# Second attention: masked score and row maximum in one VectorE operation per head, and the stage written out without loops

## The chip, the core and the metric

The kernel runs on one core of a Trainium2 chip. The metric is device time in microseconds, the median of three runs. Where one execution was profiled, its own time and the span of its trace stand beside it.

## What is computed

A two-layer gated block over x of 16 batches, 128 tokens and 256 channels. Each layer is a normalised cross attention to a context of 128 rows and then a mixture of experts, each added to x with a gate. The change is in the second layer's attention, 16 heads of 16 channels, whose q and output projections are quantised to 8 bits in effect:

```python
q = _w8a8_linear(x, wq, bq).reshape(B, N, H, D).transpose(0, 2, 1, 3)
k = (cond @ wk.T + bk).reshape(B, L, H, D).transpose(0, 2, 1, 3)
scores = jnp.einsum('bhnd,bhld->bhnl', q, k) * inv_sqrt_d + mask[:, None]
attn = jax.nn.softmax(scores, axis=-1)
o = jnp.einsum('bhnl,bhld->bhnd', attn, v)
return _w8a8_linear(o, wo, bo)
```

Here inv_sqrt_d is 1/sqrt(16) = 0.25, and the mask is one 128 by 128 tile per batch, shared by the heads.

## The kernel before

The kernel runs in stages, each a block in which every engine has its own written-out queue of instructions and waits on counters of the others; all engines meet between blocks. The second attention (`attention1`, L786) is one of them. Before it comes the first expert stage (`experts`, L1299), which at its end also prepares constants for this attention: the scales of the quantised weights `swb` (L1738) and the gated output bias `gbo` (L1839). After it comes the second expert stage.

In `attention1` a batch is 128 tokens on the 128 partitions. Every engine starts with a lead-in for the first batches and then runs `step(b)` for the 16 batches through `all_batches` (L62): a loop of three turns over four batches written out, and the last four batches behind it. A step works on several batches at once. The orders are fixed by hand:

- TensorE (L1255): transposes the inputs of batch b+4, scores of chunks 0 and 1 of batch b+3 (a chunk is four heads, one PSUM bank of 128x512), transpose of o for b, projections of q, k and v for b+4, scores of chunks 2 and 3, `transpose_qo` for b, `transpose_q` for b+4, then `weigh` for b+1 (L1242): transposes of E by chunk (L1193) with the weighted values (L1205) in two halves, and the output projection of b between them. Scores of a chunk wait until the chunk two before it has been masked (L1182).
- VectorE (L1120): `score` chunks 0 and 1 of b+3, `quantise` of b (L1072, seven operations), `scale_q` (L1023) and `bias_kv` (L1032) of b+4, `score` chunks 2 and 3 of b+3 with the maximum, `finish` of b (L1095), `collect` of b+1 (L1063, a reciprocal L1066 and the copy of o). `mask_scores` (L1047) takes a chunk of scores out of PSUM in one operation, times 0.25 plus mask, into S (L1054). `maxima` (L1058) waits for all four chunks and takes the negated maximum of 16 heads in one reduction (L1061), which frees ScalarE's exponents and SP's next loads by `max_ready`.
- ScalarE (L979): 16 exponents of b+2, one per head with the negated maximum as bias and the sum as accumulator (L950), `evacuate_inputs` of b+4 after the first eight, `evacuate_qo` of b, `evacuate_q` of b+4, and the four evacuations of transposed E of b+1 (L959). The exponents of a batch also wait for the reciprocal of the batch before (L948).
- GpSimd (L901): spreads the keys of b+4 by head (L891) and adds the result of b to x. SP (L863): loads context and mask of b+4 once the maximum of b is there.

Of the kernel before, what the change touches and what calls it, by code (L numbers as in the profile page):

```python
# [11 lines left out]
ACT = mybir.ActivationFunctionType  # L12
# [3 lines left out]
P = 128  # L16
# [18 lines left out]

H1, HD1 = 16, 16
QEPS = 1e-8
ROUND = 1.5 * 2.0 ** 23


# [30 lines left out]
def all_batches_first_apart(engine, body):  # L71

    for u in range(U):
        body(Batch(0, u))
    with engine.Fori(1, NB // U - 1) as t:
        for u in range(U):
            body(Batch(t, u))
    for u in range(U):
        body(Batch(NB // U - 1, u))


class Memory:
# [703 lines left out]
def attention1(nc, a, keep):  # L786

    with ExitStack() as ctx:
# [49 lines left out]
        t_done, xt_ready, q_proj, q_scaled, q_biased, qT_done, qT_ready = m.sems(  # L838
            "t_done xt_ready q_proj q_scaled q_biased qT_done qT_ready")
        kv_proj, k_biased, v_ready, k_spread = m.sems("kv_proj k_biased v_ready k_spread")  # L840
        scored, masked, max_ready, exp_done = m.sems("scored masked max_ready exp_done")
        e_T, eT_ready, av_done, den_inv, o_ready, o_T = m.sems("e_T eT_ready av_done den_inv o_ready o_T")
        o_step, qo_ready, qo_T, qoT_ready, out_proj, y_scaled, y_biased, x_added = m.sems(
            "o_step qo_ready qo_T qoT_ready out_proj y_scaled y_biased x_added")
# [9 lines left out]
        @block.sync  # L854
        def _(sp):
            def load_inputs(b):
                sp.dma_start(ctxT[:, b.u], a["ctxT"][b.j].rearrange("(k p) t -> p k t", p=P)).then_inc(ctx_loaded[b.u], 16)
                sp.dma_start(maskb[:, b.u, :], a["mask1"][b.j]).then_inc(mask_loaded[b.u], 16)

            for u in range(U):  # L860
                load_inputs(Batch(0, u))

            def step(b):  # L863
                if not b.ahead(U).known_past(NB):
                    sp.wait_ge(max_ready, b.after(1, 1))
                    load_inputs(b.ahead(U))

            all_batches(sp, step)

        @block.gpsimd  # L870
        def _(pool):
            layernorm_gpsimd(nc, pool, veps, rstd, minus_half, s_const, s_veps, s_rstd)

            nc.gpsimd.memset(headmask[:], 1.0).then_inc(padded, 1)
            nc.gpsimd.memset(vpad[:].rearrange("p u h d -> p (u h d)"), 0.0).then_inc(padded, 1)
            pool.wait_ge(padded, 2)
            nc.gpsimd.affine_select(out=headmask[:], in_=headmask[:], compare_op=ALU.is_ge, fill=0.0, base=0,
                                    pattern=[[-HD1, 8]], channel_multiplier=1).then_inc(padded, 1)
            pool.wait_ge(padded, 3)
            nc.gpsimd.affine_select(out=headmask[:], in_=headmask[:], compare_op=ALU.is_ge, fill=0.0, base=HD1 - 1,  # L880
                                    pattern=[[HD1, 8]], channel_multiplier=-1).then_inc(padded2, 1)
            pool.wait_ge(padded2, 1)

            def spread(b):

                v = b.u % 2
                pool.wait_ge(k_biased, b.after(1, 1))
                if not known_first(b, 2):
                    pool.wait_ge(scored, b.after(4, -4))
                for k in range(KT):  # L890
                    last = nc.gpsimd.tensor_tensor(kexp[:, v, 8 * k:8 * k + 8, :],  # L891
                                                   kT[:, k:k + 1, :].broadcast_to([P, 8, P]),
                                                   headmask[:].unsqueeze(2).broadcast_to([P, 8, P]), ALU.mult)
                last.then_inc(k_spread, 1)

            pool.sem_inc(y_biased, Y_FREE)
            pool.sem_inc(x_added, ADD_FREE)
            for u in range(U):
                spread(Batch(0, u))

            def step(b):  # L901
                if not b.ahead(4).known_past(NB):
                    spread(b.ahead(4))

                pool.wait_ge(y_scaled, b.after(1, PSF_FREE + 1))
                pool.wait_ge(x_added, b.after(1, ADD_FREE))
                nc.gpsimd.tensor_tensor(y2[:], y1[:, b.u % 2, :], gbo[:], ALU.add).then_inc(y_biased, 1)
                pool.wait_ge(y_biased, b.after(1, Y_FREE + 1))
                xj = keep.x[:, b.j, :]
                nc.gpsimd.tensor_tensor(xj, xj, y2[:], ALU.add).then_inc(x_added, 1)  # L910

            all_batches(pool, step)
            pool.wait_ge(x_added, NB + ADD_FREE)

        @block.scalar
        def _(act):
# [25 lines left out]
            def exponents(b, c):  # L942
                v = b.u % 2
                if c == 0:
                    act.wait_ge(max_ready, b.after(1, 1))
                    if not known_first(b, 2):
                        act.wait_ge(e_T, b.after(4, -4))
                        act.wait_ge(den_inv, b.after(1, -1))  # L948
                for h in range(4 * c, 4 * c + 4):
                    last = nc.scalar.activation(E[:, v, h, :], S[:, v, h, :], ACT.Exp, bias=nmax[:, v, h:h + 1],  # L950
                                                accum_out=den[:, v, h:h + 1])
                if c == 3:
                    last.then_inc(exp_done, 1)
# [36 lines left out]
                    if more[1]:  # L990
                        evacuate_e(b.ahead(1), c)

            all_batches(act, step)

        @block.vector
        def _(dve):
# [50 lines left out]
            def mask_scores(b, c):  # L1047
                v = b.u % 2
                if c == 0:
                    dve.wait_ge(mask_loaded[b.u], b.t * 16 + 16)  # L1050
                    if not known_first(b, 2):
                        dve.wait_ge(exp_done, b.after(1, -1))
                dve.wait_ge(scored, b.after(4, c + 1))
                nc.vector.scalar_tensor_tensor(S[:, v, 4 * c:4 * c + 4, :], psS[c % 2][:], 1.0 / np.sqrt(HD1).item(),  # L1054
                                               maskb[:, b.u:b.u + 1, :].broadcast_to([P, 4, P]), ALU.mult, ALU.add)\
                    .then_inc(masked, 1)

            def maxima(b):  # L1058
                v = b.u % 2
                dve.wait_ge(masked, b.after(4, 4))  # L1060
                nc.vector.tensor_reduce(nmax[:, v, :], S[:, v], AX.X, ALU.max, negate=True).then_inc(max_ready, 1)  # L1061

            def collect(b):  # L1063
                v = b.u % 2
# [40 lines left out]
            def score(b, chunks):  # L1105
                for c in chunks:
                    mask_scores(b, c)
                if 3 in chunks:
                    maxima(b)

            for b, scored_b in ((b0, None), (b1, b0), (b2, b1), (b3, b2)):
                scale_q(b)
# [18 lines left out]
                if not n1.known_past(NB):  # L1131
                    collect(n1)

            all_batches(dve, step)

        @block.tensor
        def _(pe):
# [136 lines left out]
                else:  # L1274
                    project_out(b)

            all_batches(pe, step)


class Experts:  # L1280
# [275 lines left out]
def run_tiles(nc, keep, cfg, out):  # L1556
# [6 lines left out]
    with ExitStack() as ctx:  # L1563
# [86 lines left out]
        def _(act):  # L1650
# [81 lines left out]
            if not cfg.biased:  # L1732
# [2 lines left out]
                    nc.scalar.activation(keep.qwT[:, i], banks[i][:, 0:D].bitcast(BF16).rearrange("p (k d) -> p k d", k=KT), ACT.Copy)  # L1735
                act.wait_ge(sw_spread, 2)
                for i in range(2):
                    last = nc.scalar.activation(keep.swb[:, i, :], banks[2 + i][:, 0:D], ACT.Copy)  # L1738
                last.then_inc(swb_ready, 1)
            act.wait_ge(share_step, 3)  # L1740
            joined.scale_last(act)
# [2 lines left out]
        def _(dve):  # L1744
# [78 lines left out]
            if not cfg.biased:  # L1823
# [13 lines left out]
                dve.wait_ge(w_step, 4)  # L1837
                nc.vector.tensor_scalar(qw[:], w[:], -127.0, None, ALU.max).then_inc(qw_ready, 1)
                nc.vector.tensor_scalar(keep.gbo[:], keep.bob[:], keep.gate[:, 1:2], None, ALU.mult)  # L1839
            dve.wait_ge(share_step, 3)  # L1840
            joined.add_scaled(dve)
            if not cfg.biased:
# [262 lines left out]
```

## Time and profile before

| | us |
|---|---|
| median of 3 runs | 1119.79 |
| lowest and highest | 1119.43, 1120.23 |
| profiled execution, its own time | 1119.77 |
| span of its trace | 1118.0 |
| VectorE busy in the span | 778.4 (70%) |
| TensorE busy in the span | 803.5 (72%) |
| ScalarE busy in the span | 559.7 (50%) |

In the trace TensorE is PE, its loads of weights PEld, VectorE DVE, ScalarE ACT, GpSimd POOL and SyncE SP. A line of the timeline has the start in us from the span's start, how long the instruction or the run of like instructions lasted, the engine, the line of the kernel, the operation, what it writes and reads (names without buffer numbers, a_ for this attention, L_ for the experts), how many, and in brackets the idle time of the engine before it with what ended it. Ends of matmuls are modelled. PEclk is the granted clock of TensorE as a share of full speed.

### The profile page before, as it was taken

The numbers are of one execution on the slowest core, as the hardware profiler recorded it, in microseconds if no ns is written. First come the engines' busy times: TensorE is split into PE (matmuls) and PEld (weight loads), VectorE is DVE, ScalarE is ACT, GpSimd is POOL, SyncE is SP. The second block draws the span as 40 slices with busy tenths as digits, with TensorE's granted clock in tenths as the row PEclk, the third lists the DMA queues.
The fourth block names the chain that finished last, engine by engine and source line by source line (L and its number), as shares of the span: only waits on it lengthen the run. The fifth ranks groups of instructions, "written<-read, shape, count | busy, mean of one in ns | idle before, by whom it ended". The sixth has DMA issues, their size and how long they took to land. (4 is left out here: it accounts for less than half of the span.)

```text
span 1118.0 us, 22011 instructions
## 1 busy us (share of the span) xinstructions
PE 803.5 (72%) x6146; PEld 542.9 (49%) x6147; DVE 778.4 (70%) x2011; ACT 559.7 (50%) x1471; POOL 509.8 (46%) x590
## 2 busy tenths in 40 slices
PE   1588888888862876630668888866339999999950
PEld 1223333332361654420335555546218999999940
DVE  7888878888159221165758888745886878888858
ACT  2046666666722433333277887852125656565532
POOL 5623344440022677753314535412145666666634
PEclk9569999999955899965789999965559999999985
DMA  7846656653052333361000000003922222222339
GB/s 238 181 94 130 138 117 133 125 121 68 3 188 59 94 102 99 102 194 38 7 15 15 21 14 14 1 1 114 411 93 67 92 91 87 91 89 89 86 121 301
DMA packets 107016, 113.06 MB, mean 101 GB/s; under 512 B 10704, under 2 KB 97632, under 8 KB 106208
## 3 DMA queue, kind: packets, MB, share of 16 engines
q1 hardware_dynamic: 91056, 76.46, 24.6%
q0 software_dynamic: 12288, 33.57, 9.8%
q10 hardware_dynamic: 3616, 2.36, 1.0%
q8 instruction: 25, 0.41, 0.2%
q14 instruction: 31, 0.25, 0.1%
HBM read 76.12 MB, written 36.24 MB: 100 GB/s over the span
## 5 line engine op out<-in xcount | busy, mean ns | idle before, releaser
L547 DVE TENSOR_REDUCE a_nm<-a_psA 128x2 f32<-128x512 f32 x256 | 167.8, 686 | 41.4 <-PE a_psA L645 39.2
L491 ACT ACTIVATE a_E<-a_psB 128x512 f32<-128x512 f32 x256 | 146.1, 597 | 91.6 <-PE a_psB L680 67.2
L1867 PE MATMUL L_t_psG<-L_t_xT,L_t_wtile 128*128 128x128 f32 x1280 | 160.2, 279 | 1.8 <-ACT L_t_xT L1659 1.5
L1867 PEld LDWEIGHTS L_t_psG<-L_t_xT,L_t_wtile 128*128 128x128 f32 x1280 | 154.7, 194 | 13.9 <-issue 10.0
L1630 POOL DMA_INDIRECT L_results<-L_t_y,L_target x128 | 127.6, 997 | 72.0 <-DVE L_t_y L1797 53.2
L1624 POOL DMA_INDIRECT L_t_x<-L_normed,L_source x128 | 124.6, 973 | 58.8 <-PE L_t_psX L1855 33.3
L680 PE MATMUL a_psB<-a_qstk,a_kstk 60*128 60x256 bf16 x512 | 97.1, 283 | 30.6 <-DMA a_kstk<-a_stack 11.9
L891 POOL TENSOR_TENSOR a_kexp<-a_kT,a_headmask 128x1024 f32<-128x1024 f32 x32 | 60.0, 1897 | 110.5 <-DVE a_kT L1037 84.1
L645 PE MATMUL a_psA<-a_kstk,a_qstk 60*128 60x256 bf16 x512 | 105.3, 301 | 5.9 <-DVE a_nm L547 3.3
L950 ACT ACTIVATE a_E<-a_S,a_nmax 128x128 f32<-128x128 f32 x256 | 98.7, 389 | 2.5 <-DVE a_rden L1066 2.5
L1686 ACT ACTIVATE L_t_wtile<-L_wup 128x1024 f32 x80 | 83.5, 1045 | 23.5 <-issue 14.1
L696 PE MATMUL a_psND<-a_E,a_vpad 128*32 128x256 f32 x1024 | 85.5, 408 | 0.1
L680 PEld LDWEIGHTS a_psB<-a_qstk,a_kstk 60*128 60x128 bf16 x512 | 31.4, 95 | 111.1 <-issue 42.2
L1890 PE MATMUL L_t_psY<-L_wdown,L_t_h 128*128 x320 | 82.5, 380 | 1.2 <-DVE L_t_y L1797 1.1
L1770 DVE TENSOR_TENSOR L_t_biased<-L_t_psG,L_up_bias 128x512 f32<-128x512 f32 x80 | 55.3, 691 | 34.1 <-PE L_t_psG L1867 33.0
L1762 DVE TENSOR_TENSOR L_t_glu<-L_t_psG,L_t_sig 128x96 f32<-128x96 f32 x48 | 12.3, 257 | 89.5 <-ACT L_t_sig L1671 89.5
L1183 PE MATMUL a_psS<-a_kexp,a_qT 128*128 128x512 f32 x128 | 67.3, 651 | 8.2 <-DVE a_S L1054 7.9
L1659 ACT ACTIVATE L_t_xT<-L_t_psX 128x256 f32<-128x256 f32 x128 | 48.6, 380 | 45.3 <-PE L_t_psX L1855 45.2
L1855 PE MATMUL L_t_psX<-ident,L_t_x 128*128 128x128 f32 x256 | 51.9, 286 | 17.8 <-DMA L_t_x<-L_normed,L_source 17.3
L1671 ACT ACTIVATE L_t_sig<-L_t_gate 128x256 f32<-128x256 f32 x80 | 33.4, 417 | 55.7 <-DVE L_t_gate L1774 55.7
L1890 PEld LDWEIGHTS L_t_psY<-L_wdown,L_t_h 128*128 128x128 f32 x320 | 54.6, 190 | 6.1 <-issue 2.0
L1054 DVE SCALAR_TENSOR_TENSOR a_S<-a_psS,a_maskb 128x512 f32<-128x512 f32 x64 | 42.8, 686 | 19.7 <-PE a_psS L1183 19.6
(243 smaller groups left out, 1691.3 us busy)
## 6 DMA issues: line engine op xcount, KB each, us to landing
L_t_rows<-L_results SPq DMA_DIRECT2D x24, 512.0 KB, 4.7
a_stack<-a_hi SPq DMA_DIRECT2D x32, 192.0 KB, 2.4
a_qstk<-a_stack SPq DMA_DIRECT2D x32, 192.0 KB
a_kstk<-a_stack SPq DMA_DIRECT2D x32, 192.0 KB
a_stack<-a_mid SPq DMA_DIRECT2D x32, 128.0 KB, 2.2
L_normed<-L_r_xn SPq DMA_DIRECT2D x2, 2048.0 KB, 8.9
L_wdown<-in_L_down SPq DMA_DIRECT2D x1, 4096.0 KB, 34.9
L_wup<-in_L_up SPq DMA_DIRECT2D x1, 3072.0 KB, 17.8
```

The costliest lines, as they stand in the source:

```text
L491: nc.scalar.activation(E[:, c % 8], psB[c % 2][:], ACT.Exp, scale=SCALE0).then_inc(b_exp, 1)
L547: nc.vector.tensor_reduce(nm[:, v, tt, 4 * k + e:4 * k + e + 3:2], psA[c % 2][:], AX.X, ALU.max, negate=True).then_inc(a_max, 1)
L645: done = nc.tensor.matmul(psA[c % 2][:, x, :], qstk[r, b.u, p, tt * P:tt * P + P], kstk[r, b.u, p, :], start=True, stop=True)
L680: done = nc.tensor.matmul(psB[c % 2][:, st, :], kstk[r, b.u, h // 2, st * P:st * P + P], qstk[r, b.u, h // 2, :], start=True, stop=True)
L696: last = nc.tensor.matmul(psND[v][32 * i:32 * i + 32, q // 2, :], vpad[:, b.u, st, head(4 * q + i), :], E[:, (4 * q + i) % 8, st, :], star ...
L950: last = nc.scalar.activation(E[:, v, h, :], S[:, v, h, :], ACT.Exp, bias=nmax[:, v, h:h + 1], accum_out=den[:, v, h:h + 1])
L1183: nc.tensor.matmul(psS[c % 2][:], qT[:, v, c // 2, :], kexp[:, v, 4 * c:4 * c + 4, :], start=True, stop=True).then_inc(scored, 1)
L1624: nc.gpsimd.indirect_dma_start(x[:, n % XB, :], None, cfg.normed, bass.IndirectOffsetOnAxis(ap=cfg.source[:, n:n + 1], axis=0))\
L1630: nc.gpsimd.indirect_dma_start(cfg.results, bass.IndirectOffsetOnAxis(ap=cfg.target[:, n:n + 1], axis=0), y[:, n % XB, :], None).then_inc( ...
L1686: nc.scalar.activation(wtile[:, b.u % 2], cfg.wup[:, bass.ds(e, 1)].rearrange("p o k f -> p (o k) f"), ACT.Copy)\
L1867: last = nc.tensor.matmul(psG[b.u][:, f * P:f * P + P], wtile[:, b.u % 2, k, f * P:f * P + P], xT[:, b.u % 2, k, :], start=(k == 0), stop= ...
L1890: last = nc.tensor.matmul(psY[v][:], hidden, cfg.wdown[:, bass.ds(e, 1), k, :], start=(k == 0), stop=(k == HT - 1))
```

## The change

The mask and the maximum of a head become one VectorE operation, `tensor_tensor_reduce`: it adds score and mask, multiplies by -1, writes the result to S and gives the least element of the row, so S holds the negated score and `nmax` the negated maximum as before. Sixteen of them run per batch, four per chunk, and the last of a chunk counts `masked`. The reduction and its counter `max_ready` go; who waited for it waits for the fourth chunk of `masked`. The exponent takes S with a scale of -1. The operation has no factor of 0.25 to give the score alone, so that goes into q's weight scale and q's bias ahead of the stage. All engines of the stage run the 16 steps written out, by a new `batch_by_batch`, and none has a loop.

```diff
+BIGGEST = float(np.finfo(np.float32).max)
...
+def batch_by_batch(body):
+
+    for j in range(NB):
+        body(Batch(j // U, j % U))
...
@@ sync
             def step(b):
                 if not b.ahead(U).known_past(NB):
-                    sp.wait_ge(max_ready, b.after(1, 1))
+                    sp.wait_ge(masked, b.after(4, 4))
                     load_inputs(b.ahead(U))
 
-            all_batches(sp, step)
+            batch_by_batch(step)
...
@@ scalar (and all_batches to batch_by_batch here, in gpsimd, vector and tensor)
                 if c == 0:
-                    act.wait_ge(max_ready, b.after(1, 1))
+                    act.wait_ge(masked, b.after(4, 4))
...
-                    last = nc.scalar.activation(E[:, v, h, :], S[:, v, h, :], ACT.Exp, bias=nmax[:, v, h:h + 1],
+                    last = nc.scalar.activation(E[:, v, h, :], S[:, v, h, :], ACT.Exp, bias=nmax[:, v, h:h + 1], scale=-1.0,
                                                 accum_out=den[:, v, h:h + 1])
...
@@ vector
                 dve.wait_ge(scored, b.after(4, c + 1))
-                nc.vector.scalar_tensor_tensor(S[:, v, 4 * c:4 * c + 4, :], psS[c % 2][:], 1.0 / np.sqrt(HD1).item(),
-                                               maskb[:, b.u:b.u + 1, :].broadcast_to([P, 4, P]), ALU.mult, ALU.add)\
-                    .then_inc(masked, 1)
-
-            def maxima(b):
-                v = b.u % 2
-                dve.wait_ge(masked, b.after(4, 4))
-                nc.vector.tensor_reduce(nmax[:, v, :], S[:, v], AX.X, ALU.max, negate=True).then_inc(max_ready, 1)
+                for h in range(4 * c, 4 * c + 4):
+                    last = nc.vector.tensor_tensor_reduce(
+                        out=S[:, v, h, :], in0=psS[c % 2][:, h % 4, :], in1=maskb[:, b.u, :], scale=-1.0, scalar=BIGGEST,
+                        op0=ALU.add, op1=ALU.min, accum_out=nmax[:, v, h:h + 1])
+                last.then_inc(masked, 1)
...
                 for c in chunks:
                     mask_scores(b, c)
-                if 3 in chunks:
-                    maxima(b)
...
@@ experts, scalar
-                    last = nc.scalar.activation(keep.swb[:, i, :], banks[2 + i][:, 0:D], ACT.Copy)
+                    last = nc.scalar.activation(keep.swb[:, i, :], banks[2 + i][:, 0:D], ACT.Copy,
+                                                scale=1.0 if i else 1.0 / np.sqrt(HD1).item())
...
@@ experts, vector
                 nc.vector.tensor_scalar(keep.gbo[:], keep.bob[:], keep.gate[:, 1:2], None, ALU.mult)
+                nc.vector.tensor_scalar(keep.bqb[:], keep.bqb[:], 1.0 / np.sqrt(HD1).item(), None, ALU.mult)
```

## Rows read from the trace of the kernel before

**Rows 1.** Windows of busy time of lead-in and body: engine busy us (x), PEclk, DMA share, GB/s

```profile
540.00:560.00 20.00, 11.53 (x32) 5.02 (x32) 17.03 (x30) 5.98 (x14) 6.92 (x4) 0.74 0.03 10
...
620.00:640.00 20.00, 17.97 (x140) 11.83 (x138) 16.94 (x37) 16.47 (x69) 8.05 (x6) 1.00 0.03 10
```

**Rows 2.** Timeline of TensorE, six marks: start us, us, engine line op out<-in xcount [idle before <-releaser]

```profile
594.88 0.65 PE L1205 MATMUL a_psN<-a_ET,a_vpad 128*32 128x128 f32 x16 [0.69 <-ACT a_ET L959]
...
640.90 0.64 PE L1205 MATMUL a_psN<-a_ET,a_vpad 128*32 128x128 f32 x16 [0.69 <-ACT a_ET L959]
...
652.83 0.64 PE L1205 MATMUL a_psN<-a_ET,a_vpad 128*32 128x128 f32 x16 [0.69 <-ACT a_ET L959]
...
664.07 0.64 PE L1205 MATMUL a_psN<-a_ET,a_vpad 128*32 128x128 f32 x16 [0.69 <-ACT a_ET L959]
...
687.10 0.65 PE L1205 MATMUL a_psN<-a_ET,a_vpad 128*32 128x128 f32 x16 [0.69 <-ACT a_ET L959]
...
721.86 0.65 PE L1205 MATMUL a_psN<-a_ET,a_vpad 128*32 128x128 f32 x16 [0.69 <-ACT a_ET L959]
```

**Rows 3.** Timeline of VectorE over one step, 633 to 643 us

```profile
633.28 0.41 DVE L1076 TENSOR_TENSOR a_o<-a_psX,a_rden 128x256 f32<-128x256 f32 x1
...
636.03 0.43 DVE L1030 TENSOR_TENSOR a_qb<-a_qs,bqb 128x256 f32<-128x256 f32 x1
...
636.38 0.60 DVE L1037 TENSOR_SCALAR a_kT<-a_psKV,bk 128x128 f32<-128x128 f32 x2
...
636.90 0.41 DVE L1044 TENSOR_TENSOR a_vpad<-a_psKV,bvb 128x256 f32<-128x256 f32 x1
...
637.23 1.28 DVE L1054 SCALAR_TENSOR_TENSOR a_S<-a_psS,a_maskb 128x512 f32<-128x512 f32 x2
...
638.54 2.29 DVE L1061 TENSOR_REDUCE a_nmax<-a_S 128x16 f32<-128x2048 f32 x1
...
640.74 0.47 DVE L1099 SCALAR_TENSOR_TENSOR a_y<-a_psX,a_so,swb 128x256 f32<-128x256 f32 x1
...
641.13 0.24 DVE L1066 RECIPROCAL a_rden<-a_den 128x16 f32<-128x16 f32 x1
...
642.71 0.69 DVE L1054 SCALAR_TENSOR_TENSOR a_S<-a_psS,a_maskb 128x512 f32<-128x512 f32 x1 [0.68 <-PE a_psS L1183]
```

**Rows 4.** Timeline of TensorE and ScalarE in the same step

```profile
636.80 0.39 PE L1173 MATMUL a_psTQ<-ident,a_qb 128*128 128x128 f32 x2
...
637.02 1.04 PE L1193 MATMUL a_psE<-ident,a_E 128*128 128x128 f32 x8
...
641.41 0.40 ACT L950 ACTIVATE a_E<-a_S,a_nmax 128x128 f32<-128x128 f32 x1 [0.56 <-DVE a_rden L1066]
```

**Rows 5.** Groups of VectorE by line and shape: xcount | busy us, mean ns | idle before

```profile
L1054 DVE SCALAR_TENSOR_TENSOR a_S<-a_psS,a_maskb 128x512 f32<-128x512 f32 x64 | 42.8, 686 | 19.7 <-PE a_psS L1183 19.6
...
L1061 DVE TENSOR_REDUCE a_nmax<-a_S 128x16 f32<-128x2048 f32 x16 | 36.6, 2286 | 0.6
...
L129 DVE BATCH_NORM_AGGREGATE a_mv<-a_stats 128x2 f32<-128x6 f32 x16 | 1.5, 157 | 0.1
...
L1762 DVE TENSOR_TENSOR L_t_glu<-L_t_psG,L_t_sig 128x96 f32<-128x96 f32 x48 | 12.3, 257 | 89.5 <-ACT L_t_sig L1671 89.5
```

**Rows 6.** Timeline of small VectorE instructions and of ScalarE's exponents, lead-in

```profile
517.32 0.38 DVE L129 BATCH_NORM_AGGREGATE a_mv<-a_stats 128x2 f32<-128x6 f32 x4
...
559.24 0.38 ACT L950 ACTIVATE a_E<-a_S,a_nmax 128x128 f32<-128x128 f32 x1
...
559.53 0.18 ACT L950 ACTIVATION_READ_ACCUMULATOR a_E<-a_S,a_nmax 128x1 f32 x1
...
559.63 0.39 ACT L950 ACTIVATE a_E<-a_S,a_nmax 128x128 f32<-128x128 f32 x1
```

**Rows 7.** Timeline of VectorE before the stage, and of TensorE at a loop turn

```profile
493.53 13.33 DVE L1978 SCALAR_TENSOR_TENSOR x<-L_t_rows,L_share,x 128x256 f32<-128x256 f32 x24 [5.43 <-DMA L_t_rows<-L_results]
...
630.65 1.98 PE L1183 MATMUL a_psS<-a_kexp,a_qT 128*128 128x512 f32 x4 [0.15 <-issue]
```

More of the change, by code:

```diff
@@ L840, in attention1 @@
         kv_proj, k_biased, v_ready, k_spread = m.sems("kv_proj k_biased v_ready k_spread")
-        scored, masked, max_ready, exp_done = m.sems("scored masked max_ready exp_done")
+        scored, masked, exp_done = m.sems("scored masked exp_done")
         e_T, eT_ready, av_done, den_inv, o_ready, o_T = m.sems("e_T eT_ready av_done den_inv o_ready o_T")
@@ L910, in step @@
                 nc.gpsimd.tensor_tensor(xj, xj, y2[:], ALU.add).then_inc(x_added, 1)
-            all_batches(pool, step)
+            batch_by_batch(step)
             pool.wait_ge(x_added, NB + ADD_FREE)
@@ L991, in step @@
                         evacuate_e(b.ahead(1), c)
-            all_batches(act, step)
+            batch_by_batch(step)
         @block.vector
@@ L1132, in step @@
                     collect(n1)
-            all_batches(dve, step)
+            batch_by_batch(step)
         @block.tensor
@@ L1275, in step @@
                     project_out(b)
-            all_batches(pe, step)
+            batch_by_batch(step)
 class Experts:
```

## The prediction

> **What bounds the kernel now.** The page's chain of work that ended last names lines of the last stage only, so I read the second attention from other views. It stands alone between two blocks in which all engines meet: what its last batch gains, the span gains.
>
> First the windows of busy time. In the body of the stage the granted clock is 1.00 and TensorE, VectorE and ScalarE are busy 18.0, 16.9 and 16.5 of 20 us [rows 1]. None is full: the bound is a round in which they wait for each other. In the lead-in VectorE is busy 17.0 of 20 us and the clock, a mean over its two levels, is 0.74 [rows 1].
>
> Then the timeline, with one mark per batch: TensorE's second half of `weigh_values` (L1205). From 594.88 to 721.86 there are 11 steps, 11.54 us each on average; 11.93 and 11.24 us stand side by side [rows 2]. Two rounds explain the two lengths.
> - Round one, ScalarE and TensorE: eight exponents, `evacuate_inputs`, projections of q, k and v, two scores, transposes of E, four evacuations, next exponents. It needs 11.24 us, the step in which nothing else ends a wait [rows 2].
> - Round two adds VectorE's tail: mask of chunks 2 and 3, the maximum over 16 heads, `finish`, then the reciprocal. ScalarE's next exponents waited 0.56 us for that reciprocal [rows 4]. The step after it is the long one.
>
> So before, about 0.3 us of the mean step (11.54 against 11.24) is VectorE's tail and the loop turns. That is all that a shorter tail can give: the other round is next.
>
> **The change, part by part.** *Removed from VectorE, per batch:* four masks of 0.686 us and one maximum of 2.286 us [rows 5]. In the queue they hold the engine for less than they last: from chunk 2's start to `finish` is 640.74 - 637.23 = 3.51 us, and chunks 0 and 1 take some 0.6 us each, so 4.7 us [rows 3].
>
> *Added:* sixteen fused operations on 128 columns. How far apart they start, p, is the unknown, and the trace of before has no such operation. Two masks of 512 columns last 1.28 us together, one 0.69, so they start 0.59 us apart; a bias of 256 columns out of PSUM holds the queue for 637.23 - 636.90 = 0.33 us [rows 3]. The 256 columns between them cost 0.26, so 128 columns take 0.33 - 0.13 = 0.20 us. Then the accumulator has to come out. ScalarE's exponent with a sum shows it as a second instruction, ACTIVATION_READ_ACCUMULATOR [rows 6]; I take it that VectorE has one too. The Trainium skill says so ("VectorE: DVE Perf Modes", section on two Vector instructions with no wait between them): an operation that also writes its accumulator is two instructions. The second instruction of ScalarE is in this trace; for VectorE no row of before shows it. Its smallest price on VectorE is that of a small instruction: four in 0.38 us, the last lasting 0.157, so (0.38 - 0.157) / 3 = 0.07 us apart [rows 5, 6]. My value is p = 0.20 + 0.07 = **0.27 us**. Bounds: 0.20 if the read-out is free; above, the whole 128-column operation with no overlap, 0.257 (96 columns, PSUM with SBUF [rows 5]) plus 32 columns of 0.001 each, 0.29, plus 0.07, gives 0.36. I stay near the lower end because the VectorE rows that don't depend on each other overlap throughout this step [rows 3].
>
> *Moved:* a chunk is now maximum and mask at once, so chunks 0 and 1, which stand ahead of `quantise`, cost 8p instead of the 1.28 us of a pair of masks [rows 3]. That makes a new round three: mark, transposes, scores, VectorE's eight operations, `quantise`, `scale_q`, transposes of q and E, evacuations, mark.
> - Mark to the first mask: 642.71 - 640.90 = 1.81 us [rows 2, 3].
> - Eight fused operations: 8p.
> - `quantise` to the end of `scale_q`: 636.03 + 0.43 - 633.28 = 3.18 us [rows 3].
> - Hand-over to TensorE 0.04, that of the reciprocal to ScalarE (641.13 + 0.24 to 641.41) [rows 3, 4].
> - Transpose of q to transposes of E 0.22; from there to the mark 640.90 - 637.02 = 3.88 us [rows 2, 4].
>
> Sum: 9.13 us + 8p. With p = 0.27 that is **11.29 us**, so round three, by 0.05 us over round one, sets the step. Queued behind chunks 0 and 1 on VectorE is `quantise`; behind its result wait TensorE's `transpose_qo`, in the same queue the transposes of q and E, and behind those ScalarE's evacuations. GpSimd's spread of the keys starts later by as much, but it has until the next step and is busy 8.1 of 20 us [rows 1]. The tail with the maximum is no longer late: 8p = 2.16 us in place of the 3.51 us [rows 3].
>
> Eleven steps: 11 x (11.29 - 11.54) = **-2.8 us**.
>
> *The ends.* In the lead-in three batches pass VectorE, each 16p - 4.7 = -0.4 us; TensorE's slow scores cover part of that, so I count half, -0.6. In the last step with scores chunks 0 and 1 cost 8p - 1.3 = +0.9 us ahead of `transpose_qo`. The unrolled code saves the turn of the loop: TensorE waited 0.15 us for issue at one [rows 7], and the two turns inside the eleven steps are in their mean already; the exit I take at -0.4, bounds 0 and -0.5. Straight code must be fetched: the first turn of the loop, when it was new, took 640.90 - 594.88 = 46.0 us, the second 687.10 - 640.90 = 46.2 [rows 2], so I count 0. Ends together -0.1.
>
> *Edits with no price:* `bqb` scaled once, 256 columns like L1030's 0.43 us [rows 3], lies in VectorE's 5.43 us idle before the first sum of rows [rows 7], and if that cover were gone would cost its 0.4 us; the scale of -1 in the exponent and of 0.25 in `swb` are constants of instructions that run anyway; SP waits for the last mask and not for the maximum, for loads that are needed four batches later.
>
> Sum: -2.8 - 0.1 = -2.9 us. The profiled execution took 1119.77 us (span 1118.0 and 1.77 around it), 0.02 below the median of the runs: 1119.8 - 2.9 = **1116.9 us**.
>
> One rule speaks against the change. In the rows the fixed part of a VectorE operation is 0.07 us of the queue (0.33 less 256 columns of 0.001) [rows 3]. The Trainium skill ("VectorE: DVE Perf Modes", section on the TRN2 errata) has a fixed latency that every instruction pays, 120 cycles at 0.96 GHz out of PSUM and 58 out of SBUF, and advises tiles of 512 elements or more. By its figures, an estimate: (120 + 128) / 0.96 + 59 / 0.96 = 0.32 us, a step of 11.69 and some 1122.9 us. The masks' 0.59 us agrees with 58 cycles, not with 120.
>
> **The rivals.** (A smallest difference that this kernel can tell from none is about 0.2%, 2.2 us.)
> 1. *Slower: the read-out waits for the whole operation.* Place: chunks 0 and 1 ahead of `quantise`. It decides from p = 0.30, where 9.13 + 8p passes 11.54. For it: the key bias, 128 columns with a scalar per row, goes at (636.90 - 636.38) / 2 = 0.26 us [rows 3], so with 0.07 p is 0.33, the step 11.77, eleven steps +2.5 and the ends +1.8: 1124.1 us. With p = 0.36: 12.01, +5.2 and +2.8: 1127.8 us. Against it: the fused operation has no scalar per row. Chance 0.31; in it lies that the operation needs two cycles a column (p = 0.40, some 1132.5 us), so that the change doesn't do in one pass what it says: 0.06. The errata rule named above would act in this place.
> 2. *No change: VectorE's pair goes like ScalarE's.* There a pair starts every 0.39 us (559.24, 559.63), as long as its main instruction lasts [rows 6]. For VectorE that is p = 0.29: 9.13 + 2.32 = 11.45, -1.0 and +0.5: 1119.3 us. For it: the only accumulator in this trace. Chance 0.24.
> 3. *The read-out is free.* p = 0.20: round one holds at 11.24, eleven steps -3.3 us, the ends -2.3: 1114.2 us. Against it: ScalarE's second row. Chance 0.08.
>
> **How the numbers follow.** My forecast, p between 0.25 and 0.275, has 0.37; with rival 3 faster by over 0.2% is 0.45, within it 0.24, slower 0.31. The range goes from rival 3's 1114.2 to rival 1 just short of its upper price, 1126.5: left out are two cycles a column, the last of rival 1 and a little below, under 2 in 10. It takes in every p from 0.20 to 0.35.
>
> **What would show it.** Right: fused operations starting 0.25 to 0.28 us apart with a short second row each, a step near 11.3 us, all steps of one length, no ScalarE wait for the reciprocal, TensorE waiting for `qb` (L1030's output). Wrong: p of 0.30 or more, and then longer waits of TensorE for `qo` or `qb` and steps of 9.13 + 8p; or steps at 11.24 whatever p, if round three is overlooked work; or idle for issue at former loop turns, if straight code comes late.

## The result, and the profile after

The changed kernel took 1112.71 us (median of 4 runs, 1111.05 to 1113.86) against 1119.92 for the kernel before: ratio 0.9939, 95% interval 0.9928 to 0.9951. Run again beside other kernels it took 1111.13 us, ratio 0.9918 (0.9904 to 0.9932). So it is faster by 0.6 to 0.8%, and by more than the range allowed: 1116.9 was forecast, 1114.2 was the lower end. The mechanism that came out inside the stage is rival 3's, and not the forecast's.

First the step. Timeline of TensorE in the changed kernel, with the same marks as [rows 2], and inside one step what TensorE waits for:

```profile
591.94 0.64 PE L1207 MATMUL a_psN<-a_ET,a_vpad 128*32 128x128 f32 x16 [0.69 <-ACT a_ET L966]
...
603.11 0.65 PE L1207 MATMUL a_psN<-a_ET,a_vpad 128*32 128x128 f32 x16 [0.69 <-ACT a_ET L966]
...
658.97 0.64 PE L1207 MATMUL a_psN<-a_ET,a_vpad 128*32 128x128 f32 x16 [0.69 <-ACT a_ET L966]
...
662.31 0.39 PE L1156 MATMUL a_psTQ<-qwT,a_qxT 128*128 128x256 bf16 x2 [0.49 <-ACT a_qxT L941]
...
666.02 0.28 PE L1221 MATMUL a_psX<-ident_bf,a_qo 128*128 128x128 bf16 x2
666.13 0.39 PE L1175 MATMUL a_psTQ<-ident,a_qb 128*128 128x128 f32 x2
...
670.15 0.64 PE L1207 MATMUL a_psN<-a_ET,a_vpad 128*32 128x128 f32 x16 [0.69 <-ACT a_ET L966]
...
714.84 0.65 PE L1207 MATMUL a_psN<-a_ET,a_vpad 128*32 128x128 f32 x16 [0.69 <-ACT a_ET L966]
```

From 591.94 to 714.84 there are eleven steps, 122.90 us, 11.17 each, and all of one length; before they were 126.98 us, 11.54 each, long beside short [rows 2]. TensorE waits neither for `qo` (L1221) nor for `qb` (L1175). It waits for ScalarE, 0.49 us for the copied inputs and 0.69 for E transposed. That is round one; the earlier copy of the inputs, below, shows that it sets the step.

The same step on VectorE:

```profile
659.68 0.43 DVE L1074 COPY a_oT<-a_psN 128x256 f32<-128x256 f32 x1 [1.99 <-PE a_psN L1207]
660.93 0.29 DVE L1062 CUSTOM_DVE_ANT_0 a_S<-a_psS,a_maskb 128x128 f32<-128x128 f32 x1 [0.81 <-PE a_psS L1185]
661.14 0.08 DVE L1062 DVE_READ_ACCUMULATOR2_ANT a_nmax<- 128x1 f32 x1
661.14 0.28 DVE L1062 CUSTOM_DVE_ANT_0 a_S<-a_psS,a_maskb 128x128 f32<-128x128 f32 x1
661.35 0.08 DVE L1062 DVE_READ_ACCUMULATOR2_ANT a_nmax<- 128x1 f32 x1
661.35 0.29 DVE L1062 CUSTOM_DVE_ANT_0 a_S<-a_psS,a_maskb 128x128 f32<-128x128 f32 x1
...
662.62 0.42 DVE L1080 TENSOR_TENSOR a_o<-a_psX,a_rden 128x256 f32<-128x256 f32 x1
...
666.55 0.28 DVE L1062 CUSTOM_DVE_ANT_0 a_S<-a_psS,a_maskb 128x128 f32<-128x128 f32 x1
...
668.23 0.48 DVE L1103 SCALAR_TENSOR_TENSOR a_y<-a_psX,a_so,swb 128x256 f32<-128x256 f32 x1
668.63 0.24 DVE L1070 RECIPROCAL a_rden<-a_den 128x16 f32<-128x16 f32 x1
```

Eight fused operations take 662.62 - 660.93 = 1.69 us of the queue: p = 0.211 us, not 0.27. Each read-out has a row of its own, and it starts at the same moment as the next main operation. The tail from chunk 2 to `finish` is 668.23 - 666.55 = 1.68 us, against 3.51 before [rows 3]. The reciprocal ends at 668.87, and the exponents that need it start at 669.99: the 0.56 us of [rows 4] is gone.

Windows of the same stretches as [rows 1]: VectorE is busy 2.8 us less in the body, TensorE and ScalarE nearly as before.

```profile
540.00:560.00 20.00, 12.26 (x31) 5.63 (x30) 15.99 (x57) 7.88 (x28) 7.47 (x4) 0.67 0.03 10
620.00:640.00 20.00, 17.59 (x147) 10.91 (x146) 14.11 (x85) 16.36 (x67) 10.34 (x8) 1.00 0.07 21
```

The edit of `bqb` (timeline of VectorE ahead of the stage) lies under the wait that is still there, 5.31 us after 5.43 [rows 7]:

```profile
486.03 0.28 DVE L1843 TENSOR_SCALAR bqb<-bqb 128x256 f32<-128x256 f32 x1
...
491.62 13.33 DVE L1982 SCALAR_TENSOR_TENSOR x<-L_t_rows,L_share,x 128x256 f32<-128x256 f32 x24 [5.31 <-DMA L_t_rows<-L_results]
```

### The profile page after: what moved, and what is told of

Read it like the earlier page. It is cut to its first block and busy times, and to the rows that moved or that the text cites. A ratio compares the mean times of both kernels' runs of the same rounds, so it can differ in the third digit from the quotient of the medians.

```text
span 1109.3 us, 21933 instructions
## 1 busy us (share of the span) xinstructions
PE 799.1 (72%) x6146; PEld 541.3 (49%) x6147; DVE 756.7 (68%) x2444; ACT 558.3 (50%) x1471; POOL 508.1 (46%) x590
## 5 line engine op out<-in xcount | busy, mean ns | idle before, releaser
L1871 PEld LDWEIGHTS L_t_psG<-L_t_xT,L_t_wtile 128*128 128x128 f32 x1280 | 154.4, 194 | 12.6 <-issue 10.6
L687 PE MATMUL a_psB<-a_qstk,a_kstk 60*128 60x256 bf16 x512 | 97.8, 286 | 29.7 <-DVE a_nm L554 11.2
L1062 DVE CUSTOM_DVE_ANT_0 a_S<-a_psS,a_maskb 128x128 f32<-128x128 f32 x256 | 56.8, 285 | 16.6 <-PE a_psS L1185 16.4
```

Of the source, the lines that this page charges most:

```text
L687: done = nc.tensor.matmul(psB[c % 2][:, st, :], kstk[r, b.u, h // 2, st * P:st * P + P], qstk[r, b.u, h // 2, :], start=True, stop=True)
L1871: last = nc.tensor.matmul(psG[b.u][:, f * P:f * P + P], wtile[:, b.u % 2, k, f * P:f * P + P], xT[:, b.u % 2, k, :], start=(k == 0), stop= ...
```

## The experiments

In the table, the start is that of the stage's first bn_stats; eleven steps run from the second copy into `oT` to the thirteenth; the stage ends with the last `finish`. These three are of the profiled execution, the time is the median, the ratio goes to the kernel before, timed with it. All times in us.

| kernel | time | ratio (95%) | start | eleven steps | stage |
|---|---|---|---|---|---|
| before | 1119.92 | | 515.88 | 126.99 | 242.87 |
| changed | 1112.71 | 0.9928 to 0.9951 | 513.97 | 122.90 | 237.28 |
| changed, again | 1111.13 | 0.9904 to 0.9932 | 516.63 | 122.91 | 236.30 |
| before, straight code | 1118.46 | 0.9982 to 1.0005 | 513.91 | 125.74 | 242.16 |
| fused, loops, memsets | 1116.62 | 0.9966 to 0.9991 | 518.00 | 124.15 | 238.03 |
| fused, straight, memsets | 1111.91 | 0.9921 to 0.9948 | 513.90 | 122.94 | 234.77 |
| fused, straight on VectorE alone | 1114.80 | 0.9948 to 0.9975 | 512.35 | 124.33 | 238.55 |
| twice ahead of `quantise` | 1135.36 | 1.0130 to 1.0159 | 517.86 | 138.75 | 260.96 |
| twice in the tail | 1116.69 | 0.9968 to 0.9990 | 513.54 | 127.07 | 242.86 |
| masks by head | 1122.58 | 1.0012 to 1.0036 | 514.93 | 130.99 | 248.06 |
| changed, inputs earlier | 1109.06 | 0.9886 to 0.9928 | 515.13 | 120.18 | 232.17 |
| before, inputs earlier | 1111.41 | 0.9903 to 0.9933 | 515.07 | 119.41 | 234.68 |
| before, straight, inputs earlier | 1110.38 | 0.9910 to 0.9937 | 514.26 | 118.88 | 234.37 |
| fused in the tail only | 1103.02 | 0.9827 to 0.9863 | 515.41 | 116.11 | 228.16 |

**Which half of the change gives the gain?** Straight code alone:

```diff
-            all_batches(dve, step)
+            batch_by_batch(step)
```
(and so for the other four engines)

> The kernel before with the five loops of this stage written out, masks and maximum as they were. Theory A (a fused operation starts every 0.21 us, its read-out takes none of VectorE's time, and the shorter tail gives the gain): VectorE's tail is still late for every other batch, so steps of about 11.2 and 11.7 us go on alternating, mean about 11.45; the stage (242.39 us before, 236.80 in the changed kernel) falls by 0.5 to 1.5 us, the time is 1118 to 1120 us. Theory B (the turns of the loops were the cost): the steps fall to about 11.2 us and the time to 1113 to 1115 us. On the time outside the stage: if straight code moves it, the first bn_stats of the stage comes near 514.0 us as in the changed kernel; if that was the spread of the runs, it lies anywhere from 514 to 516.

Steps of 11.60 and 11.21 us go on alternating: 1.25 us less over eleven steps, and a time that can't be told from before. VectorE's late tail is untouched. Next, the fused operation with the loops back; the waits stand on a memset there:

```diff
-            batch_by_batch(step)
+            all_batches(dve, step)
...
+                nc.vector.memset(scratch[:, c:c + 1], 0.0)
                 for h in range(4 * c, 4 * c + 4):
```

> The changed kernel with its five loops back; a memset of one column ahead of each chunk takes the waits of that chunk, since the counts are in registers there. Theory A: all steps near 11.2 us, as the four memsets (some 0.07 us each) lie in VectorE's idle time; the two turns inside the eleven steps and the exit cost 0.4 to 1.3 us together: stage 237.2 to 238.1 us, time 1113 to 1114.5 us. Theory B: steps near 11.5 us as before, stage above 240 us, time 1117 to 1120 us. Time outside the stage as in the run with straight code alone: if straight code sets it, the stage begins near 515.9 us.

Plain steps are 11.25 us and two at the turns 11.50 and 11.38; eleven steps 124.15. The steps are theory A's, but the median is higher than its range. Two runs separate the memsets from the loops: straight code on all five engines with the memset line above, and a kernel with no memsets and straight code on VectorE alone. The edit of the second, against the changed kernel:

```diff
-            batch_by_batch(step)
+            all_batches(pe, step)
```
(and so for SP, GpSimd and ScalarE)

> The changed kernel, straight code, with only the memset of one column ahead of each chunk that the run with loops had to have. In that run the plain steps were 11.25 us and not 11.17. If the memsets did that (register code and the wait of a chunk now stand in an instruction of its own): steps of 11.25 us, stage 0.9 us longer than the changed kernel's 236.3 to 237.3. If the loops did: 11.17 us, stage as in the changed kernel, time within 1.5 us of it (1111 to 1114 us).

> The changed kernel with loops on SP, GpSimd, ScalarE and TensorE and straight code on VectorE alone, no memset: what the fused operation brings if nothing else is written out. Theory A: plain steps 11.17 to 11.26 us, 0.1 to 0.3 us more at each of two turns, the exit 0.3 us later: stage 237 to 238 us, time 0.3 to 1.7 us over the changed kernel. If straight code is worth what the medians of the runs with loops and without say (1116.6 against 1111.1 and 1112.7 us): 4 to 5 us over it, though the stage explains 1.7 us at most; then something outside the stage depends on the loops.

The memsets cost nothing (steps of 11.17). The loops cost 0.08 us in every plain step (11.25) and 0.1 to 0.4 more at a turn. With straight code on VectorE alone the stage, 238.55 us, is a little above what was expected, and the time, 2.1 to 3.7 us over the two of the changed kernel, lies between the two theories; a part of that lies behind the stage, as the end of this section shows. The row that moved is on ScalarE, between the evacuation of q and the first of E. Timeline of ScalarE, first the kernel with loops outside VectorE, then the changed kernel:

```profile
654.34 0.38 ACT L947 ACTIVATE a_qT<-a_psTQ 128x256 f32<-128x256 f32 x1
654.79 1.09 ACT L966 ACTIVATE a_ET<-a_psE 128x512 f32<-128x512 f32 x2
```

```profile
666.61 0.38 ACT L947 ACTIVATE a_qT<-a_psTQ 128x256 f32<-128x256 f32 x1
666.99 1.09 ACT L966 ACTIVATE a_ET<-a_psE 128x512 f32<-128x512 f32 x2
...
669.99 0.39 ACT L957 ACTIVATE a_E<-a_S,a_nmax 128x128 f32<-128x128 f32 x1
```

The second instruction follows 0.45 us after the first with loops and 0.38 without, in a step that ScalarE and TensorE set. So of 4.09 us over eleven steps the fused operation, with VectorE's own straight code, gives 2.7 (126.99 to 124.33) and straight code 1.4 (124.33 to 122.90); from the other side it is 2.8 and 1.25.

**Is round three what the prediction says, and where does VectorE's time count?** Eight redundant fused operations per batch, ahead of `quantise` in one kernel (below) and in the tail in the other (there with `c >= 2`); the redundant result goes to a buffer that nobody reads.

```diff
                 for h in range(4 * c, 4 * c + 4):
+                    if c < 2:
+                        nc.vector.tensor_tensor_reduce(out=S2[:, v, h % 8, :], ..., accum_out=nmax2[:, v, h:h + 1])
                     last = nc.vector.tensor_tensor_reduce(
```

> The changed kernel with each fused operation of chunks 0 and 1 issued a second time ahead of the real one, into a buffer that nobody reads: eight more on VectorE per batch, in round three. Theory A: round three is 9.13 + 16 x 0.21 = 12.5 us and sets the step; eleven steps cost 11 x (12.5 - 11.17) = 14.6 us and lead-in and last step 2 to 6 us: time 1128 to 1134 us. If VectorE has more slack than round three says (its idle time of 1.99 + 0.81 us a step could take all 1.7 us): steps stay within 0.2 us of 11.17 and the time within 6 us of the changed kernel's.

> The same doubling for chunks 2 and 3 alone, behind the biases and ahead of `finish`: eight more on VectorE per batch, 1.7 us, in the tail. Theory A: the reciprocal, which ended 1.1 us ahead of the exponents that wait for it, is late by 0.5 us in every other batch and ScalarE waits for it again; steps alternate like before the change, mean about 11.4 us: eleven steps +2 to +3 us and as much as 1 us more at the ends: time 1115 to 1117 us, a fifth of what the same work costs ahead of `quantise`. If VectorE's work counts wherever it stands: as much as there, above 1126 us.

Ahead of `quantise` all steps are 12.61 or 12.62 us. TensorE now waits for `qo` and `qb` (its timeline in that kernel):

```profile
645.74 0.28 PE L1226 MATMUL a_psX<-ident_bf,a_qo 128*128 128x128 bf16 x2 [0.49 <-DVE a_qo L1102]
646.59 0.44 PE L1180 MATMUL a_psTQ<-ident,a_qb 128*128 128x128 f32 x2 [0.57 <-DVE a_qb L1038]
```

12.615 - 16 x 0.2115 = 9.23, so round three is 9.23 + 8p against the 9.13 worked out. Eleven steps cost 15.85 us more than in the changed kernel, where 14.6 was expected; lead-in, first step and drain cost another 8, more than expected, and the time of 1135.36 lies above its range.

In the tail the same work gives steps of 11.86 and 11.18 us in turn, 127.07 us for eleven, as long as before the change. The tail is 16 x 0.2115 = 3.38 us there, nearly the old 3.51. ScalarE's wait is back, in its timeline:

```profile
660.07 0.60 ACT L967 ACTIVATE a_ET<-a_psE 128x512 f32<-128x512 f32 x1 [0.56 <-PE a_psE L1200]
661.24 0.40 ACT L958 ACTIVATE a_E<-a_S,a_nmax 128x128 f32<-128x128 f32 x1 [0.57 <-DVE a_rden L1075]
```

So the shorter tail is what the fused operation gained, less what it costs ahead of `quantise`. From TensorE's mark to the end of the reciprocal it is 11.35 us with the old masks in straight code, 9.89 in the changed kernel and 11.58 here. Chunk 2 starts 7.20 us behind the mark with the old masks and 7.57 with fused ones: eight of them ahead of `quantise` put all that follows 0.37 us later. For that reason the eleven steps are 1.3 us longer here than in the old kernel with straight code (125.74), though the tail itself is shorter. The median of 1116.69 lies where expected, though the stage of the profiled execution is as long as before the change; the last part of this section comes back to that.

**What does the read-out cost?** The kernel before in straight code, each mask of four heads cut into four of one head, with no accumulator:

```diff
-                nc.vector.scalar_tensor_tensor(S[:, v, 4 * c:4 * c + 4, :], psS[c % 2][:], ...
+                for h in range(4 * c, 4 * c + 4):
+                    last = nc.vector.scalar_tensor_tensor(S[:, v, h, :], psS[c % 2][:, h % 4, :], ...
```

> The kernel before with straight code and each mask of four heads cut into four of one head, 128 columns, on the scalar_tensor_tensor that it used; the maximum stays one operation over 16 heads. It measures a 128-column operation out of PSUM without an accumulator. Theory A (the read-out takes none of the queue): these start 0.21 us apart like the fused ones, within 0.02; the tail is 0.4 us longer than with masks of four heads, and the mean step 11.5 to 11.9 us. Rival (the read-out does take time and the fused main operation is quicker than others): they start 0.14 us apart or closer; or, if the fused form is quick as a whole, 0.25 us or more.

Timeline of VectorE, eight masks and the maximum behind them:

```profile
627.22 1.67 DVE L1061 SCALAR_TENSOR_TENSOR a_S<-a_psS,a_maskb 128x128 f32<-128x128 f32 x8
628.92 2.29 DVE L1068 TENSOR_REDUCE a_nmax<-a_S 128x16 f32<-128x2048 f32 x1
```

Eight last 1.67 us, one 0.281 (median of its group), so they start (1.67 - 0.281) / 7 = 0.198 us apart. The read-out and all else that the fused form adds cost 0.2115 - 0.198 = 0.013 us. Behind a first step of 13.91 us, which stays unexplained, the steps alternate between 11.3 and 12.1 us, mean 11.71, as expected.

**Is round one next, and can it be shortened?** TensorE's wait of 0.49 us for the copied inputs suggests one move on ScalarE, tried on both kernels:

```diff
-                    if c == 1 and more[4]:
+                    if c == 0 and more[4]:
                         evacuate_inputs(b.ahead(4))
```

> The changed kernel once more, unaltered, beside the three others of this group. Theory A (the change acts inside its stage alone): steps of 11.17 us and a stage of 237.3 us within 0.5 us again, while the first bn_stats of the stage lies anywhere between 513.5 and 518.0 us, as in the six profiles so far; median 1112 to 1116 us. Theory C (the straight code also shortens what lies ahead of the stage): the stage begins near 514.0 us again and the median is 1111 to 1113.5 us.

> The changed kernel with ScalarE's `evacuate_inputs` behind chunk 0 of the exponents in place of chunk 1, 4 x 0.385 = 1.5 us earlier. Theory A (round one, ScalarE and TensorE, sets 11.17 us, and round three, through VectorE's eight operations, is next with 10.8 to 10.95 us: 9.13 + 8 x 0.21, or 12.62 - 8 x 0.21 from the run with these operations doubled): TensorE's wait of 0.49 us for that copy goes, the step falls to 10.8 to 10.95 us and no further; eleven steps -2.4 to -4.1 us, the first step another -0.5 to -1: 3 to 5 us under the changed kernel. Rival (TensorE's own queue is full, so that the wait only moves on): steps stay within 0.1 us of 11.17.

> The kernel before with the same one move of `evacuate_inputs`, masks, maximum and loops as they were. If VectorE's tail is a round of its own beside round one (as the prediction has it): the mean step stays within 0.15 us of 11.54 and the time within 2 us of the kernel before. If the tail is late because the projections ahead of the biases are late: both rounds shorten with the earlier copy, the mean step falls to 10.9 to 11.1 us, and the time to 1112 to 1114.5 us, as much as the whole change brought.

In the changed kernel the wait for the inputs is gone and all steps are 10.92 or 10.93 us, which is 9.23 + 8 x 0.2115 = 10.92: round three, as TensorE's wait for `qb` says.

```profile
642.90 0.44 PE L1175 MATMUL a_psTQ<-ident,a_qb 128*128 128x128 f32 x2 [0.20 <-DVE a_qb L1037]
```

The old kernel gains as much from that one line as from the whole change: 1111.41 us, mean step 10.86. Its maximum and masks are all there, and VectorE's tail comes no sooner: the reciprocal ends 11.36 us behind the mark with the earlier copy and without it. ScalarE now waits for it in every step, and not in every other one (its timeline in that kernel):

```profile
648.25 0.40 ACT L950 ACTIVATE a_E<-a_S,a_nmax 128x128 f32<-128x128 f32 x1 [0.59 <-DVE a_rden L1066]
659.18 0.40 ACT L950 ACTIVATE a_E<-a_S,a_nmax 128x128 f32<-128x128 f32 x1 [0.87 <-DVE a_rden L1066]
```

What got shorter is the way from exponents that came late to the next mark, 10.1 us in place of 11.4, since four of them and not eight stand ahead of the copy that the projections need. So the expected effect came, a little larger than expected, though not because the tail was waiting for the projections. The round through the tail holds the exponents and the copy as well; the prediction had taken the tail for a fixed 0.3 us beside round one. With both kernels in straight code:

> Masks and maximum as before, straight code, and the inputs copied earlier: beside the changed kernel with the earlier copy (stage 232.17 us, 1109.06 us) it says what the fused operation is worth once round one is short. With loops this kernel had steps of 10.64 to 11.22, mean 10.86, stage 234.68, 1111.4 us. Theory A (two masks ahead of `quantise` cost 1.28 us and eight fused operations 1.69, so the fused form is now 0.4 us longer in the round that binds, while the tail of the old form binds every other step): steps of about 10.65 and 10.9 alternate, mean 10.7 to 10.8, below the fused form's 10.93; eleven steps 1.4 to 2.5 us less, stage 232 to 234 us with its longer drain: the same time within 2 us, so that the fused operation brings nothing any more. Rival (the fused form still gives 2.5 us): mean step above 10.9, stage 234.5 us or more.

Masks and maximum with steps of 10.6 to 10.7 and 10.9 to 11.0 give 118.88 us, 1.3 less than the fused form's 120.18; lead-in, first step and drain give it back, and the times (1110.38 and 1109.06) can't be told apart. Once round one is short, the fused operation on all four chunks brings nothing that these runs can tell: it shortens the tail and lengthens round three. So each form was put where it is the shorter one: chunks 0 and 1 masked four heads at a time, chunks 2 and 3 fused, one minimum over eight heads in the tail.

```diff
+                if c < 2:
+                    nc.vector.scalar_tensor_tensor(S[:, v, 4 * c:4 * c + 4, :], psS[c % 2][:], -1.0,
+                                                   maskb[...].broadcast_to([P, 4, P]), ALU.mult, ALU.subtract).then_inc(masked, 1)
+                    return
...
+            def maxima(b):
+                dve.wait_ge(masked, b.after(4, 2))
+                nc.vector.tensor_reduce(nmax[:, v, 0:8], S[:, v, 0:8], AX.X, ALU.min).then_inc(max_ready, 1)
```

> The changed kernel with the earlier copy, and with chunks 0 and 1, ahead of `quantise`, masked again by one operation of four heads each (with the sign turned); one minimum over their eight heads stands behind chunk 3, which stays fused like chunk 2. The output is the same. Theory A (three rounds: round one, through the copied inputs, 10.6 us, the shortest step of the two runs that kept the masks; round three, through what stands ahead of `quantise`, 9.23 us + 8 x 0.21 = 10.92 us with fused operations there and 10.6 to 10.7 with two masks; the tail, 3.5 us with the old maximum, late every other step): now the tail is 8 x 0.21 + 1.15 = 2.8 us and neither it nor round three is late by much: all steps 10.6 to 10.75 us, eleven steps 2 to 3.5 us shorter than the 120.18 us of the changed kernel with the earlier copy, stage 229 to 232 us, time 1105 to 1108.5 us. Rival (VectorE is full or the split maximum costs as much as it spares): steps of 10.9 us or alternating lengths, time as there, 1109 us or more.

1103.02 us, the fastest of all, with steps of 10.55 or 10.56. Time, steps and stage (228.16) are all below what was expected; which round sets these steps was not tested. The timelines of VectorE and ScalarE show the tail's end, which is late by only 0.26 us, in every step:

```profile
640.56 0.28 DVE L1068 CUSTOM_DVE_ANT_0 a_S<-a_psS,a_maskb 128x128 f32<-128x128 f32 x1
...
642.24 1.21 DVE L1076 TENSOR_REDUCE a_nmax<-a_S 128x8 f32<-128x1024 f32 x1
643.38 0.47 DVE L1114 SCALAR_TENSOR_TENSOR a_y<-a_psX,a_so,swb 128x256 f32<-128x256 f32 x1
643.77 0.24 DVE L1081 RECIPROCAL a_rden<-a_den 128x16 f32<-128x16 f32 x1
```

```profile
644.13 0.40 ACT L958 ACTIVATE a_E<-a_S,a_nmax 128x128 f32<-128x128 f32 x1 [0.26 <-DVE a_rden L1081]
```

**What of the time outside the steps?** The changed kernel's stage began 1.91 us earlier than before in the first profile, though nothing ahead of it had changed. Theory C, that straight code does this, falls: run again, the same kernel began it at 516.63, and straight kernels lie between 513.54 and 517.86, kernels with loops between 512.35 and 518.00. The doubled tail's 513.54 is 2.3 us ahead of the kernel before as well, though its stage is as long. This spread, 5.6 us in all, is as large as the effects under study; the steps are free of it. The drain is not: 35.70 us from the thirteenth copy to the last `finish` in the changed kernel, 34.18 in the one with memsets, whose work there is the same but for them. Windows of the two, the changed kernel first (the granted clock stands third from the end):

```profile
728.00:730.00 2.00, 1.27 (x10) 0.93 (x10) 0.61 (x3) 2.00 (x13) 0.00 (x0) 0.91 0.00 0
730.00:732.00 2.00, 0.92 (x5) 0.53 (x5) 0.24 (x1) 2.00 (x8) 0.00 (x0) 0.50 0.00 0
732.00:734.00 2.00, 2.00 (x22) 1.25 (x21) 0.41 (x2) 0.62 (x2) 1.45 (x2) 0.50 0.00 0
```

```profile
728.00:730.00 2.00, 1.74 (x9) 1.33 (x7) 0.00 (x0) 2.00 (x12) 0.00 (x0) 0.50 0.00 0
730.00:732.00 2.00, 1.92 (x22) 1.22 (x22) 0.64 (x2) 1.43 (x4) 0.71 (x1) 0.69 0.00 0
732.00:734.00 2.00, 1.31 (x24) 0.79 (x20) 0.00 (x0) 0.75 (x2) 0.75 (x2) 1.00 0.00 0
```

In both, TensorE had waited 2.40 us for `qo` and the clock then fell to its lower level, 1.2 GHz; in one it was back at 2.4 GHz by 732, in the other it was still low at 738, and the second group of four transposes of E behind that wait took 1.12 us there in place of 0.66.

Behind the stage something did change, though its code is the same in all these kernels. In the second expert stage TensorE starts a tile every 2.87 us but at each turn of that stage's loop, every four tiles. There the later of two longer steps is 3.11 us in the four kernels with loops in the attention and about 3.03 in the ten with straight code on TensorE. Timeline of TensorE at such a turn, the kernel before and then the changed kernel:

```profile
991.55 0.38 PE L1855 MATMUL L_t_psX<-ident,L_t_x 128*128 128x128 f32 x2
994.66 0.38 PE L1855 MATMUL L_t_psX<-ident,L_t_x 128*128 128x128 f32 x2
```

```profile
960.10 0.38 PE L1859 MATMUL L_t_psX<-ident,L_t_x 128*128 128x128 f32 x2
963.12 0.38 PE L1859 MATMUL L_t_psX<-ident,L_t_x 128*128 128x128 f32 x2
```

From the 7th to the 74th gated product (`L_t_glu`) of that stage this makes 196.98 to 197.12 us with loops in the attention and 195.48 to 195.90 without; the two sets don't overlap. The expert stage ahead of the attention shows no such split. So straight code gave some 1.3 us outside its own stage. Straight code on VectorE alone did not; which of the other engines it takes, and why, was not tested.

## Why the prediction was wrong, step by step

- **The bound before: right, with one reading too narrow.** VectorE's tail was late every other step, and its shortening gave the fused operation's gain: lengthened again, it took all of it back. But the tail was no separate 0.3 us: its round holds the exponents and the copy of the inputs too, and the earlier copy shortened both rounds.
- **p = 0.20 + 0.07 = 0.27: the step that failed.** The first term was right (0.198). The second, the read-out at the price of a small instruction, is 0.013. That VectorE has a second instruction was right, and the Trainium skill's rule ("VectorE: DVE Perf Modes", section on two Vector instructions with no wait between them) agrees with the rows: there are 256 of each. What failed is to charge its start. ScalarE's rows were no warning: there the read-out starts 0.29 us behind its exponent and the next exponent 0.10 behind the read-out [rows 6], so it does take room in ScalarE's queue. VectorE differs, and no row of before could show that.
- **Round three sets the step: wrong, by that term.** With p = 0.211 the sum gives 10.82 us, and 10.92 with the 9.23 that two runs agree on, below round one. TensorE's wait for `qb`, named as the sign, appears only when round one is shortened. The 0.10 missing from 9.13 is in the first term: 660.93 - 658.97 = 1.96 us from the mark to the first fused operation, 1.81 for the mask before. The kernel before in straight code shows 1.91 with its masks of 512 columns, so most of it goes with straight code on VectorE and not with the new operation; why, stays open.
- **Round one 11.24: right with loops, 11.17 without.** The prediction counted the turns, and an exit at -0.4, and nothing for plain steps, in which the loops cost 0.08 us each.
- **The sum.** Eleven steps gave 4.1 us where 2.8 was forecast and 3.3 in rival 3; the 0.8 beyond rival 3 is the shorter plain step of straight code. The stage gave 5.6 and 6.6 us in two profiles; rival 3 had 5.6. That the first agrees is in part luck: rival 3 had 0.8 too little in the steps and 0.8 too much at the ends. It had a chance of 0.08, on the strength of a row of ScalarE that VectorE does not follow.
- **The range.** Its lower end had the read-out free already, so p alone does not put the time outside. The medians fell by 7.2 and 8.9 us, 1.6 and 2.3 more than the stage. The second expert stage has 1.3 of that, where the prediction had nothing: what straight code does was sought inside the stage alone. The 0.3 and 1.0 that are left are within the spread ahead of the stage and in the drain, but that they are nothing else was not shown.
- **The errata rule.** Masks of 128 columns start 0.198 us apart and fused operations 0.211. The Trainium skill's figures ("VectorE: DVE Perf Modes", section on the TRN2 errata), as an estimate, are (58 + 128) / 0.96 = 0.194 us with the smaller latency and 0.258 with the larger: starts in a queue follow the smaller one, though an input comes out of PSUM. Its advice of large tiles agrees as well: four masks of one head take 0.79 us of the queue, one of four heads 0.59 [rows 3], and cutting them made the kernel before slower.

## What to carry to other kernels

Price an instruction by how far apart starts lie in the queue, and a second row that starts with the next main one at nothing, unless a row shows otherwise. Write each round of a step as a sum and double one term on the chip: that gave 9.23 + 8p to 0.01 us, and with it the version that beat both kernels. A round through a late engine can also be shortened at another of its terms: one moved line on ScalarE gave the old kernel as much as the whole change. And a faster form belongs only where its term stands in the round that binds.

## What the runs showed of the hardware

- A VectorE operation with an accumulator, 128 columns out of PSUM with a second input from SBUF: main row 0.285 us, read-out row 0.082, starts 0.211 us apart; without the accumulator 0.198. On ScalarE the read-out does take its turn: 0.29 us behind the exponent, and 0.10 us ahead of the next [rows 6].
- Loops in place of straight code, on all five engines or on all but VectorE, cost the changed kernel 0.08 us per step of 11.2 us with no turn in it. Straight code cost nothing to fetch that could be seen in the steps: all eleven were 11.17 or 11.18 us.
- In an unchanged stage behind, a loop turn on TensorE took 0.08 us less where the stage ahead of it was straight code and not loops (3.03 against 3.11 us).
- A drain of some 35 us differed by 1.5 us between two profiles with the length of time that the granted clock stayed at its lower level after TensorE's wait of 2.40 us.
